# Local attention's query, key and value projections as three fp32r products of high and low parts

**Profile.** The page is one execution under the profiler, slowest core; times in us unless marked ns, Lnnn a source line. Parts: engine busy times, 40 slices in busy tenths (PEclk is TensorE's granted clock), DMA queues, the critical chain, the costliest instruction groups (busy, mean ns, idle before and its releaser), DMA issues.

```text
span 2489.5 us, 39876 instructions
## 1 busy us (share of the span) xinstructions
PE 2212.2 (89%) x13038; PEld 1391.6 (56%) x13038; DVE 1567.2 (63%) x4632; ACT 999.0 (40%) x3500; POOL 734.8 (30%) x629
## 2 busy tenths in 40 slices
PE   4888999889998989989998898988999889998998
PEld 2445565465644656456564566645565465644656
DVE  3457675676556675575754767558665576656765
ACT  1343434434254252542434433444434434254342
POOL 1124223233323242232422424224232232232332
PEclk8899999999999999989999999999999999999999
DMA  5101111001100012001020011100101001110011
GB/s 180 63 1 35 60 39 40 2 34 60 52 27 26 32 38 77 2 26 43 26 78 1 26 43 43 61 1 27 64 22 61 1 35 60 41 38 24 16 55 60
DMA packets 54518, 100.70 MB, mean 40 GB/s; under 512 B 11318, under 2 KB 45064, under 8 KB 51984
## 3 DMA queue, kind: packets, MB, share of 16 engines
q1 hardware_dynamic: 54288, 97.84, 11.7%
HBM read 90.79 MB, written 7.04 MB: 39 GB/s over the span
## 4 chain that ended last, share of the span: by engine, by line
issue 53%; PE 18%; POOL 15%; DVE 10%; ACT 2%; SPq 1%; POOLq 0%; DMA 0%; DVEq 0%
POOL rnorm L425 7%; PE bank L1362 4%; DVE scratch L938 4%; PE bank L1330 3%; PE bank L1375 2%; PE bank L1344 2%; POOL diag L435 2%; POOL scratch L435 2%; PE bank L1318 2%; ACT scratch L612 2%; POOL x_ffn L506 2%; PE bank L1323 1%; POOL rstd L425 1%; PE bank L1267 1%; POOL scratch L431 1%
## 5 line engine op out<-in xcount | busy, mean ns | idle before, releaser
L425 POOL TENSOR_TENSOR rnorm<-ssq,half_power 128x8 f32<-128x8 f32 x128 | 211.4, 1652 | 468.4 <-ACT scratch L592 468.4
L817 DVE CUSTOM_DVE_ANT_0 scratch<-bank,near 128x512 f32<-128x512 f32 (+3 forms) x512 | 227.1, 486 | 140.2 <-issue 140.2
L569 ACT ACTIVATE scratch<-bank,key_bias 128x256 f32<-128x256 f32 (+3 forms) x512 | 240.0, 524 | 166.9 <-PE bank L1159 160.3
L435 POOL TENSOR_TENSOR diag<-square,neg_max 128x512 bf16<-128x512 f32 x192 | 195.6, 1039 | 366.4 <-DVE neg_max L928 214.2
L938 DVE RECIPROCAL scratch<-bank 128x512 f32<-128x512 f32 (+1 forms) x80 | 217.1, 2714 | 123.1 <-PE bank L1362 122.9
L1255 PE MATMUL bank<-wqkv,hT 128*128 128x512 f32 x512 | 245.2, 624 | 28.6 <-POOL hT L431 22.6
L592 ACT ACTIVATE scratch<-bank 128x64 f32<-128x64 f32 x1024 | 212.6, 250 | 58.1 <-DVE scratch L892 57.9
L612 ACT ACTIVATE scratch<-bank 128x512 f32<-128x512 f32 (+1 forms) x256 | 125.8, 546 | 254.8 <-PE bank L1330 254.7
L1448 PE MATMUL bank<-stack,w_high 128*114 128x512 f32 (+1 forms) x768 | 226.8, 411 | 0.0
L592 ACT ACTIVATION_READ_ACCUMULATOR scratch<-bank 128x1 f32 x1024 | 209.6, 237 | 0.0
L928 DVE CUSTOM_DVE_ANT_0 stack<-bank,square 128x256 fp32r<-128x256 f32 (+1 forms) x512 | 168.8, 386 | 42.1 <-issue 41.4
(11 more groups left out here) (189 smaller groups left out, 4272.1 us busy)
## 6 DMA issues: line engine op xcount, KB each, us to landing
wqkv<-in_L_ffn_wqkv_dram SPq DMA_DIRECT2D x17, 1536.0 KB, 6.5
w<-w_scratch SPq DMA_DIRECT2D x16, 1364.0 KB, 6.2
w<-in_L_ffn_w_dram SPq DMA_DIRECT2D x17, 570.0 KB
wo<-in_L_ffn_wo_dram SPq DMA_DIRECT2D x17, 512.0 KB, 4.0
y<-in_L_attn_x_dram SPq DMA_DIRECT2D x9, 512.0 KB, 4.8
mod_row<-mod_scratch SPq DMA_DIRECT2D x8, 512.0 KB, 4.9
x_res<-in_L_attn_x_dram SPq DMA_DIRECT2D x8, 512.0 KB, 4.0
out_dram<-x_res SPq DMA_DIRECT2D x8, 512.0 KB, 4.1
```

The costliest lines, as they stand in the source:

```text
L425: return e.tensor_tensor(dst, src, half_power[:, 0:width], ALU.pow)
L435: return e.tensor_tensor(dst.rearrange("p (t c) -> p t c", t=NT), square[:, 0:1, :].to_broadcast([P, NT, P]), values.rearrange("p (t o) -> ...
L569: e.activation(probs1[:, kt % 2, 2 * pair + a, 0:w], bank[((2, 3), (4, 7))[unit % 2][a]][:, 0:w], ACT.Exp, scale=SLOPE[h], bias=key_bias[: ...
L817: e.tensor_tensor_reduce(masked1[:, 2 * (it % 2) + a, 0:w], bank[score_bank(g, pair, it) + a][:, 0:w], near[:, NEAR[it]:NEAR[it + 1]], -1. ...
```

**Timings so far.**

- time, median of 3 runs: 2487.84 us (2484.22 to 2497.74)
- profiled execution: its own time, its span: 2491.63 us, 2489.5 us
- TensorE (PE) busy: 2212.2 us, 89% of the span
- VectorE (DVE) busy: 1567.2 us, 63%
- ScalarE (ACT) busy: 999.0 us, 40%
- GpSimd (POOL) busy: 734.8 us, 30%
- mean granted TensorE clock: 0.965 of full speed
- units' projection, L1255, all matmul records: 245.2 us of PE
- values' projection, L1267, all matmul records: 116.7 us of PE
- inverse norms on POOL, L425, 128x8: 128 of 1652 ns each

**Reference program.**

```python
def _layer(x, wqkv, qs, ksc, wo, lg, lb, w1, b1, w2, b2):
    h = shift_token(x)                 # second half of the features comes from the token before
    qkv = h @ wqkv                     # [512, 256] @ [256, 1536], fp32
    q, k, v = jnp.split(qkv, 3, axis=-1)
    ...
    q = l2norm(q) * qs
    k = l2norm(k) * ksc
    q, k = rotary_xpos(q, k)
    o = local_attention(q, k, v)
    x = x + o @ wo
    h = layernorm(shift_token(x)) * lg + lb
    a, g = jnp.split(h @ w1 + b1, 2, axis=-1)
    return x + (a * gelu(g)) @ w2 + b2
```

**Modification.** ScalarE copies `wqkv` of the layer to an fp32r high part; GpSimd (for k = 0) and VectorE (for k = 1) subtract it from the weights to get the low part. This is done for layer 0 in the last two head groups of the first attention, and for layer 1 while the feed-forward of layer 0 finishes. The transposed stream is split too: ScalarE's copy now writes fp32r `x_high`, and VectorE subtracts it from the PSUM bank into `x_low` (`low_features`). Each projection becomes six fp32r matmuls in place of two fp32 ones. The parts lie in places of `stack` that are free at that time. GpSimd's zero of the first column moves ahead of the two reciprocal roots (`power`) of the second norm. The next layer's weights are loaded once the split is done, not once the values are projected.

```diff
+        wq_low = [stack[:, (1 + 4 * k) * T:(4 + 4 * k) * T] for k in range(KD)]
...
+        x_high, x_low = (stack[:, a * T:(a + 2) * T].rearrange("p (k q) -> p k q", k=KD) for a in (20, 22))
...
 SyncE
-                    e.wait_ge(s_vp2, at(i, s_vp2, NT * (l + 1)))
+                    e.wait_ge(s_wql0, at(i, s_wql0, 3 * (l + 1)))
+                    e.wait_ge(s_wql1, at(i, s_wql1, 3 * (l + 1)))
                     load_layer(e, nxt, 0)
...
 GpSimd
+                def low_weights():
+                    e.wait_ge(s_wqh, at(i, s_wqh, low_weights.done + 3))
+                    for c in range(3):
+                        e.tensor_tensor(wq_low[0][:, c * T:(c + 1) * T], wqkv2[:, 0, c * T:(c + 1) * T],
+                                        wq_high(0, c).bitcast(F32), ALU.subtract).then_inc(s_wql0, 1)
+                low_weights.done = 0
+                low_weights()
+                e.wait_ge(s_t1, at(i, s_t1, H1 * NT))
+                fill(x_zero, zero_one[:, 0:1]).then_inc(s_zero, 1)
                 for n in range(2):
                     e.wait_ge(s_var, at(i, s_var, n + 1))
                     power(rstd[:, 2 * n:2 * n + 2], small[:, 0, 2 * n:2 * n + 2], 2).then_inc(s_rstd, 1)
-                e.wait_ge(s_v, at(i, s_v, 2))
-                fill(hT[:, 1:2, 0:1], zero_one[:, 0:1]).then_inc(s_zero, 1)
...
+                    if l + 1 < DEPTH:
+                        e.wait_ge(s_a, at(i, s_a, HT * (l + 1)))
+                        low_weights.done = 6 * (l + 1)
+                        low_weights()
+                        fill(x_zero, zero_one[:, 0:1]).then_inc(s_zero, 1)
...
 ScalarE
+                def high_projection(k, c):
+                    e.activation(wq_high(k, c), wqkv2[:, k, c * T:(c + 1) * T], ACT.Copy).then_inc(s_wqh, 1)
...
+                        if g >= NG1 - 2 and 1 <= step:
+                            high_projection(g - NG1 + 2, step - 1)
...
-                        e.activation(hT[:, 0, half], bank[0][:, half], ACT.Copy).then_inc(s_sT, 1)
-                        e.activation(hT[:, 1, to], bank[1][:, to.start - 1:to.stop - 1], ACT.Copy).then_inc(s_sT, 1)
+                        e.activation(x_high[:, 0, half], bank[0][:, half], ACT.Copy).then_inc(s_sT, 1)
+                        e.activation(x_high[:, 1, to], bank[1][:, to.start - 1:to.stop - 1], ACT.Copy).then_inc(s_sT, 1)
...
+                    if l + 1 < DEPTH:
+                        e.wait_ge(s_a, at(i, s_a, HT * (l + 1)))
+                        e.wait_ge(s_lw[0], at(i, s_lw[0], 16 * (l + 2)))
+                        for k in range(KD):
+                            for c in range(3):
+                                high_projection(k, c)
...
 VectorE
+                def low_projection(l):
+                    for c in range(3):
+                        e.wait_ge(s_wqh, at(i, s_wqh, 6 * l + 4 + c))
+                        e.tensor_tensor(wq_low[1][:, c * T:(c + 1) * T], wqkv2[:, 1, c * T:(c + 1) * T],
+                                        wq_high(1, c).bitcast(F32), ALU.subtract).then_inc(s_wql1, 1)
+                def low_features(l, n):
+                    half, to = slice(n * T // 2, (n + 1) * T // 2), slice(n * T // 2 + 1, min((n + 1) * T // 2 + 1, T))
+                    e.wait_ge(s_sT, at(i, s_sT, (2 * l + n) * KD + 1))
+                    e.tensor_tensor(x_low[:, 0, half], bank[0][:, half], x_high[:, 0, half].bitcast(F32),
+                                    ALU.subtract).then_inc(s_slo, 1)
+                    e.wait_ge(s_sT, at(i, s_sT, (2 * l + n + 1) * KD))
+                    e.tensor_tensor(x_low[:, 1, to], bank[1][:, to.start - 1:to.stop - 1], x_high[:, 1, to].bitcast(F32),
+                                    ALU.subtract).then_inc(s_slo, 1)
...
+                        if step == 3 and g == NG1 - 1:
+                            low_projection(0)
...
                     e.wait_ge(s_vec, at(i, s_vec, tally[0]))
+                    if n:
+                        low_features(0, 0)
                     e.wait_ge(s_rstd, at(i, s_rstd, n + 1))
...
+                    for n in range(0 if l else 1, 2):
+                        low_features(l, n)
                     for unit in range(5):
                         rotated(unit)
...
+                    if l + 1 < DEPTH:
+                        low_projection(l + 1)
                     for n in range(2):
                         e.wait_ge(s_f, at(i, s_f, l * 2 + n + 1))
...
 TensorE
-                    e.wait_ge(s_zero, at(i, s_zero, 1))
-                    e.wait_ge(s_lw[0], at(i, s_lw[0], 16 * (l + 1)))
+                    e.wait_ge(s_zero, at(i, s_zero, l + 1))
+                    e.wait_ge(s_wql0, at(i, s_wql0, 3 * (l + 1)))
+                    e.wait_ge(s_wql1, at(i, s_wql1, 3 * (l + 1)))
...
-                        for k in range(KD):
-                            ins = e.matmul(bank[UNIT_BANK[unit]][:, :], hT[:, k, t * P:(t + 1) * P],
-                                           wqkv2[:, k, 0:2 * INNER].rearrange("p (n a c) -> p a n c", n=2, a=2)[:, a, :, :],
-                                           start=(k == 0), stop=(k == KD - 1))
+                        if unit == 2:
+                            e.wait_ge(s_slo, at(i, s_slo, (2 * l + 2) * KD))
+                        for n, (x, w) in enumerate(((x_high, wq_high_qk), (x_high, wq_low_qk), (x_low, wq_high_qk))):
+                            if n == 2 and unit == 0:
+                                e.wait_ge(s_slo, at(i, s_slo, (2 * l + 1) * KD))
+                            for k in range(KD):
+                                ins = e.matmul(bank[UNIT_BANK[unit]][:, :], x[:, k, t * P:(t + 1) * P],
+                                               w[k][:, :, a * T // 2:(a + 1) * T // 2],
+                                               start=(n == 0 and k == 0), stop=(n == 2 and k == KD - 1))
```

More of the change, by code:

```diff
@@ L131, in adaln_block @@
         w1_low = stack[:, 18 * T:18 * T + KD * 2 * HID].rearrange("p (k n) -> p k n", k=KD)
+        wq_low = [stack[:, (1 + 4 * k) * T:(4 + 4 * k) * T] for k in range(KD)]
+        wq_low_qk = [w[:, 0:2 * T].rearrange("p (n c) -> p n c", n=2) for w in wq_low]
+        wq_high_qk = [stack[:, 9 * T:11 * T].rearrange("p (n c) -> p n c", n=2),
+                      stack[:, 13 * T:23 * T].rearrange("p (n c) -> p n c", n=2)[:, :, 0:T]]
+        wq_high_v = [stack[:, a * T:(a + 1) * T] for a in (11, 19)]
+        wq_low_v = [w[:, 2 * T:3 * T] for w in wq_low]
+        x_high, x_low = (stack[:, a * T:(a + 2) * T].rearrange("p (k q) -> p k q", k=KD) for a in (20, 22))
+        x_zero = stack[:, 20 * T:24 * T].rearrange("p (n k q) -> p n k q", n=2, k=KD)[:, :, 1, 0:1]
         masked2 = stack[:, 16 * T:18 * T].rearrange("p (n c) -> p n c", n=4)
@@ L227, in adaln_block @@
         s_xT = sem("stream_transposed", DEPTH * 2)
-        s_zero = sem("first_column_zeroed", 1)
+        s_zero = sem("first_column_zeroed", DEPTH)
         s_sT = sem("layer_features_ready", DEPTH * 2 * KD)
+        s_slo = sem("layer_low_features_ready", DEPTH * 2 * KD)
+        s_wqh = sem("wqkv2_high_ready", DEPTH * KD * 3)
+        s_wql0 = sem("wqkv2_low_ready", DEPTH * 3)
+        s_wql1 = sem("other_wqkv2_low_ready", DEPTH * 3)
         s_qk2 = sem("qk2_ready", DEPTH * 2 * NT)
@@ L299, in adaln_block, with wq_high @@
         UNITS = 2 * NT
+        def wq_high(k, c):
+            return wq_high_qk[k][:, c, :] if c < 2 else wq_high_v[k]
         def local_score_bank(pair, n):
@@ L558, in _ @@
                     stack_pair(m)
+                def high_projection(k, c):
+                    e.activation(wq_high(k, c), wqkv2[:, k, c * T:(c + 1) * T], ACT.Copy).then_inc(s_wqh, 1)
+                e.wait_ge(s_lw[0], at(i, s_lw[0], 16))
                 unit = 0
@@ L1265, in project_v @@
                             e.wait_ge(s_m2, at(i, s_m2, l * 2 * H2 + 2))
-                        for k in range(KD):
-                            ins = e.matmul(bank[V_BANK[t]][:, :], hT[:, k, t * P:(t + 1) * P],
-                                           wqkv2[:, k, 2 * INNER:3 * INNER], start=(k == 0), stop=(k == KD - 1))
+                        for n, (x, w) in enumerate(((x_high, wq_high_v), (x_high, wq_low_v), (x_low, wq_high_v))):
+                            for k in range(KD):
+                                ins = e.matmul(bank[V_BANK[t]][:, :], x[:, k, t * P:(t + 1) * P], w[k],
+                                               start=(n == 0 and k == 0), stop=(n == 2 and k == KD - 1))
                         ins.then_inc(s_vp2, 1)
```

**Outcome.** About level: a run takes 0.31% more time than it did.

The changed kernel takes 2496.69 us (median of 9 runs, 2493.91 to 2499.31); the kernel before, run beside it, 2489.36 us (9 runs, 2480.68 to 2497.74). The ratio is 1.0031 with a 95% interval of 1.0015 to 1.0046: 7 us slower, within half a per cent, and on the other side of the forecast 2484.

A forecast was written before the change was run, and what follows sets the result against it. The prediction took a loop without TensorE (VectorE, ScalarE, GpSimd) to set the projection stage's end. Per sequence 2.5 us gained less 2.0 lost gave 0.5, 4 us in all: 2484 us, range 2458 to 2510.

The forecast's parts named there:

- TensorE runs ahead of the loop: Projection stage: TensorE saves about 0.32 us on each of 12 products, 3.9 us a layer, most only turning into waiting.
- the head of layer 1 loses 1.2 us a sequence: Layer 1's start: VectorE must subtract the stream's second half first, so the first rotation starts about 1.2 us later.
- the head of layer 0 gains 1.3 us: Layer 0's first unit: GpSimd's zero comes earlier, VectorE's subtractions and the stream's second half replace it; 1.3 us gained.
- the end of the first attention loses 0.8 us: First attention's end: VectorE's last weight subtraction comes just ahead of its copy of the last heads; 0.8 us lost.
- the last value tiles give 0.6 us in each layer: Projection stage: the last two value tiles hold up copies and scores; 0.6 us gained in each layer, 1.2 us.
- The sum: Whole kernel, per sequence: 2.5 us gained and 2.0 lost, leaving 0.5 us gained, 4 us in all.
- The way to the other side that was named: First pair: TensorE, emptied by 3 us, gets the lower clock; 2 us lost per layer, about 2516 us; slower, 0.23.

**Why the prediction was wrong.**

**Main cause.** The change is slower because VectorE's added subtractions stand on its list ahead of work that the whole chain waits for: 1.37 us a sequence are lost at the end of the first attention and 1.18 us at the head of layer 1, and most of what an earlier zero gives at the head of layer 0 is used up. With the same split and the same products, and the subtractions in these three places moved into VectorE's waits or behind the work that was waited for, the kernel takes 2456.6 us, a ratio of 0.9864 to the kernel before and 40 us less than the change as it was made (2496.7). Some 6 us of these 40 are the clock at the end of the first attention, which stayed full there more often than the moves explain.

**That TensorE runs ahead of the loop** in which VectorE, ScalarE and GpSimd rotate, square, norm and scale each unit of queries and keys, **so that most of its saving becomes waiting:** right. A unit fell from about 1.72 to 1.45 us and the projections' busy time by 46 us, while the time rose by 7 us. Making every unit and value tile 0.47 us longer with a fourth product brought under a third of the added work into the time (26 us of 90).

**That the head of layer 1 loses 1.2 us a sequence,** because VectorE must subtract the second half of the stream before the first rotation: right, 1.18 us measured. Rotating first and subtracting behind it gave 1.51 us back and brought the kernel to 2489.1 us.

**That the head of layer 0 gains 1.3 us:** this step failed in its size; 0.69 us came. GpSimd's zero, for which TensorE had waited 2.82 us, came earlier, and the forecast let VectorE's added subtractions take back a part of that, but took them too lightly. The zero moved alone, in the kernel before the change, made this stretch 2.86 us shorter and the kernel 21 us faster (2469.0 us). The subtractions took 2.2 us of that back: the first unit waited 1.16 us for the low features of its half, and the first rotation stood behind those of the other half. With the subtractions moved in all three places this stretch was 2.66 us shorter than before the change.

**That the end of the first attention loses 0.8 us:** the mechanism was right and the size was not; 1.37 us were lost. Only 0.56 us are the delay of VectorE's copy by the weight subtraction ahead of it. The other 0.81 us are the clock's, for which the forecast had no term: TensorE waited 1.42 us for the copy and no longer 0.81, and none of the eight sequences then did the next transposes and the output projection wholly at the full clock, where three had before. With that subtraction moved behind the copy four did, and the kernel took 2487.2 us. Over all seven kernels, one trace of each, 1 of 24 sequences kept the full clock there behind a wait of 1.42 us and 19 of 32 behind one of 0.81 us. So the late copy makes the fall likelier; what decides in the single sequence isn't shown.

**That the last value tiles give 0.6 us in each layer:** the step was right for layer 1 (0.57 us from the first scaling to the first reciprocal) and too large for layer 0 (0.26 us in the mean, 0.1 to 0.2 us without one slow sequence of each kernel). There ScalarE became free before VectorE had done the last rotation, so the next link took the gain.

**The sum.** Forecast were 2.5 us gained and 2.0 lost in a sequence; measured were 1.5 gained (0.69 + 0.26 + 0.57) and 2.55 lost (1.37 + 1.18). With 0.27 us gained in the other stretches, 0.76 us remain lost, 6 us in eight sequences. A difference of two sums of like size had no safe sign, and two terms mis-sized by some 0.6 us each, the head of layer 0 and the end of the first attention, turned it.

**The way to the other side that was named,** that an emptier TensorE is granted the lower clock around the first pair of queries and keys that it turns, at 2 us a layer: the fall came, the price did not. In seven of eight sequences of each layer the clock fell around the first pair, before the change in none; but in layer 0 the six sequences with this fall alone took 26.54 to 26.65 us from the first scaling to the first reciprocal, and the one without it 26.54. In layer 1, too, the stretch that holds it became shorter. The clock cost time in another place, behind VectorE's late copy.

**What to carry to other kernels.**

When an engine that works in order is given extra work, read in the trace where it waits and put the work there; 2.1 us of subtractions a sequence cost nothing in one place of the list, and 9.5 us of the kernel's time over eight sequences a few operations earlier. When a change comes with a small reorder beside it, time the reorder alone: here the moved zero was worth 21 us, the split with its subtractions out of the way 12 us more, and the two together were hidden by three places on VectorE's list. Some 4 or 5 us of each of these gains came, in the profiled executions, with a clock that stayed full more often at the end of the first attention.

**What was not expected of the hardware.**

The same subtraction on VectorE takes 0.69 us alone and more than twice that while GpSimd subtracts too. Between the layers, in the kernel after (timeline):

```profile
1167.85 4.73 POOL L483 TENSOR_TENSOR stack<-wqkv,stack 128x512 fp32r<-128x512 f32 x3 [15.31 <-ACT stack L592]
...
1168.32 4.80 DVE L882 TENSOR_TENSOR stack<-wqkv,stack 128x512 fp32r<-128x512 f32 x3 [0.29 <-ACT stack L592]
```

Three take 4.80 us on VectorE and 4.73 us on GpSimd side by side; three of VectorE's alone took 1.89 us when the weights' subtraction was moved, and GpSimd's shortest single one took 1.27 us. The Trainium skill's page "SBUF — State Buffer" ("SBUF: two separate sides") says that the two engines share a pair of ports that one instruction holds to its end; the two rows agree in kind. It cost next to nothing here: in this sequence the first half of the feed-forward's sum came 1.65 us later and the second half at the same time, as TensorE's second product set it. In the mean the stretch to layer 1 grew by 0.23 us.

The other surprise is how far a wait reaches through the clock. At the end of the first attention sequences of one and the same kernel differ by over 2 us, 6.51 against about 8.9, by whether the granted clock stayed at its upper level (1.00 or some 0.65 in the mean of the stretch), and before the change three and five of the eight fell on either side. In the 10 us ahead of any of these falls TensorE was never idle for longer than 1.42 us at a time.
